# RWKV-style attention stage: five-way token mixing and decay products placed on paired array tiles, with PSUM banks and issue order reassigned

## The edit

- The first mixing product gives 128 of its 160 hidden rows. The other 32, padded with 32 zero columns to 64, are made next to the 64 rows of the decay's hidden layer, each in one half of bank X1 (64-column tiles of the array); one tanh covers both, where there were two.
- The decay logits and the fifth mixing factor both read that 128-row tile, one from each half (64-row tiles), into X2 and X1. The values move to X0. The waits of the X banks follow.
- The values are read in order by the product of the states, and the regrouping of columns moves to VectorE's masking read of X2.
- The second halves of the spread keys: on ScalarE from step 2 of the group to the end of the group before, on VectorE from step 3 to step 1. The fifth factor moves from step 2 to step 3, the dispatch of group n - 2 from step 3 to step 5 behind the scaling of the keys, except in the last group.
- On GpSimd the norm of a group precedes the scatter of the group before it; at the end the norm of group 6 stands between the two halves of the scatter of group 5.

```diff
@@ -179,9 +179,8 @@
         vr = sb("vr", [P, GT])
         xin = sb("xin", [P, GTOK])
         hid1 = sb("hid1", [P, GTOK])
-        hid2 = sb("hid2", [D_MIX, GTOK])
         xf = [sb(f"xf{i}", [P, GTOK]) for i in range(NF)]
-        hdec = sb("hdec", [D_DECAY, GTOK])
+        hdec = sb("hdec", [P, GTOK])
         ew = sb("ew", [P, GTOK])
...
-        s_kx = sem("lion_keys_spread")
+        s_kx = [sem(f"lion_keys_spread_{i}") for i in range(2)]
...
             for f in range(NF):
-                r = D_MIX * (f % 4)
+                r = D_MIX * f if f < 4 else D_DECAY
                 sp.dma_start(maa_w2[r:r + D_MIX, f // 4, :], w["maa_w2"][f]).then_inc(s_w, 16)
...
 
             def mix_hidden(k):
                 pe.wait_ge(s_xin, k + 1)
-                mm(X1, maa_w1[:, 0:P], xin[:], start=True, stop=True)
-                mm(X0[0:D_MIX, :], maa_w1[:, P:P + D_MIX], xin[:], start=True, stop=True).then_inc(s_h, 1)
+                mm(X1, maa_w1[:, 0:P], xin[:], start=True, stop=True).then_inc(s_h, 1)
 
             def first_factors(k):
                 pe.wait_ge(s_ht, k + 1)
@@ -367,26 +366,30 @@
                     rows = slice(D_MIX * f, D_MIX * f + D_MIX)
                     mm(bank_f, maa_w2[rows, 0, :], hid1[rows, :], start=True, stop=True).then_inc(s_mm, 1)
 
-            def last_factors(k):
+            def next_factors(k):
                 if k >= 2:
                     pe.wait_ge(s_lnv, k - 1)
                 mm(X2, maa_w2[2 * D_MIX:3 * D_MIX, 0, :], hid1[2 * D_MIX:3 * D_MIX, :], start=True, stop=True).then_inc(s_mm, 1)
                 pe.wait_ge(s_xf, NF * k + 1)
                 mm(X0, maa_w2[3 * D_MIX:P, 0, :], hid1[3 * D_MIX:P, :], start=True, stop=True).then_inc(s_mm, 1)
+
+            def decay_hidden(k):
+
                 pe.wait_ge(s_xf, NF * k + 2)
-                mm(X1, maa_w2[0:D_MIX, 1, :], hid2[:], start=True, stop=True).then_inc(s_mm, 1)
-
-            def decay_and_values(k):
+                mm(X1[0:D_DECAY, :], dec_w1[:], xf[0][:], start=True, stop=True, skip_group_check=True)
+                mm(X1[D_DECAY:P, :], maa_w1[:, P:P + 2 * D_MIX], xin[:], start=True, stop=True,
+                   skip_group_check=True).then_inc(s_hd, 1)
+
+            def logits_and_values(k):
+
+                pe.wait_ge(s_hdt, k + 1)
                 pe.wait_ge(s_xf, NF * k + 3)
-                mm(X2[0:D_DECAY, :], dec_w1[:], xf[0][:], start=True, stop=True).then_inc(s_hd, 1)
-                pe.wait_ge(s_xf, NF * k + 5)
+                mm(X2, dec_w2[:], hdec[0:D_DECAY, :], start=True, stop=True).then_inc(s_wd, 1)
+                mm(X1, maa_w2[D_DECAY:P, 1, :], hdec[D_DECAY:P, :], start=True, stop=True).then_inc(s_mm, 1)
+                pe.wait_ge(s_xf, NF * k + 4)
                 for t in range(GT):
-                    i = mm(X1[:, t * P:(t + 1) * P], xf[2][:, t * P:(t + 1) * P], wT[:, 2, :], start=True, stop=True)
+                    i = mm(X0[:, t * P:(t + 1) * P], xf[2][:, t * P:(t + 1) * P], wT[:, 2, :], start=True, stop=True)
                 i.then_inc(s_v, 1)
-
...
             def gate(k):
                 if k >= 2:
@@ -394,9 +397,9 @@
                 mm(X2, wT[:, 3, :], xf[4][:], start=True, stop=True).then_inc(s_g, 1)
 
             def keys(k):
+                pe.wait_ge(s_xf, NF * k + 5)
+                mm(X1, wT[:, 1, :], xf[1][:], start=True, stop=True)
                 pe.wait_ge(s_vt, k + 1)
-                mm(X1, wT[:, 1, :], xf[1][:], start=True, stop=True)
-                pe.wait_ge(s_ew, k + 1)
                 mm(X0, wT[:, 0, :], xf[3][:], start=True, stop=True).then_inc(s_rk, 1)
...
-                    i = mm(X2[:, t * P:(t + 1) * P], kt[:, t ^ 1, :], by_group(vt[:, t ^ 1, :]), start=True, stop=True)
+                    i = mm(X2[:, t * P:(t + 1) * P], kt[:, t ^ 1, :], vt[:, t ^ 1, :], start=True, stop=True)
...
@@ -423,6 +426,8 @@
 
             def project_out(n):
                 pe.wait_ge(s_yn, n + 1)
+                if n + 2 < NG:
+                    pe.wait_ge(s_ew, n + 3)
                 for t in range(GT - 1):
                     i = mm(X2[:, t * PE8:(t + 1) * PE8], yn[:, t * P:(t + 1) * P], woe[:], start=True, stop=True)
                 i.then_inc(s_o, 1)
...
                 if m % 4 == 0:
-                    pe.wait_ge(s_kx, 4 * n + 2 * (m // 4) + 2)
+                    pe.wait_ge(s_kx[m // 4], 2 * n + 2)
...
                         elif m == 2:
-                            last_factors(n + 1)
+                            next_factors(n + 1)
+                            decay_hidden(n + 1)
                         elif m == 3:
-                            decay_and_values(n + 1)
-                        elif m == 4:
-                            decay_logits(n + 1)
+                            logits_and_values(n + 1)
                         elif m == 5:
...
-            for a in (c0[:, 0:2], c1[:, 0:2], c2[:, 0:1], pad[:], vr[:], base[1][:, 0:4]):
+            for a in (c0[:, 0:2], c1[:, 0:2], c2[:, 0:1], pad[:], vr[:], base[1][:, 0:4],
+                      maa_w1[:, NF * D_MIX:6 * D_MIX]):
                 nc.gpsimd.memset(a, 0.0).then_inc(s_zero, 1)
 
-            def scatter(n):
+            def scatter(n, picks=(0, 1)):
 
                 b = n % 2
                 pool.wait_ge(s_slot, n + 1)
-                for k in range(2):
+                for k in picks:
...
-            for n in range(NG):
+            for n in range(NG - 1):
+                if n:
+                    norm(n - 1)
                 if n >= 2:
                     scatter(n - 2)
                 if n:
-                    norm(n - 1)
                     nc.gpsimd.drain()
+            scatter(NG - 3, (0,))
+            norm(NG - 2)
+            scatter(NG - 3, (1,))
+            nc.gpsimd.drain()
             scatter(NG - 2)
             norm(NG - 1)
             nc.gpsimd.drain()
...
-                i.then_inc(s_kx, 1)
+                i.then_inc(s_kx[half], 1)
 
             def mix_hidden(k):
                 act.wait_ge(s_h, k + 1)
-                op(hid1[:], X1, ACT.Tanh)
-                op(hid2[:], X0[0:D_MIX, :], ACT.Tanh).then_inc(s_ht, 1)
-
-            def decay_and_values(k):
+                op(hid1[:], X1, ACT.Tanh).then_inc(s_ht, 1)
+
+            def decay_hidden(k):
                 act.wait_ge(s_hd, k + 1)
-                op(hdec[:], X2[0:D_DECAY, :], ACT.Tanh).then_inc(s_hdt, 1)
+                op(hdec[:], X1, ACT.Tanh).then_inc(s_hdt, 1)
+
+            def values(k):
                 act.wait_ge(s_v, k + 1)
                 if k:
                     act.wait_ge(s_vd[(k - 1) % 2], 16 * ((k - 1) // 2) + 16)
-                op(vt[:].rearrange("p t c -> p (t c)"), X1, ACT.Copy).then_inc(s_vt, 1)
+                op(vt[:].rearrange("p t c -> p (t c)"), X0, ACT.Copy).then_inc(s_vt, 1)
...
-                op(ew[:], X0, ACT.Exp, bias=decay[:, 0:1]).then_inc(s_ew, 1)
+                op(ew[:], X2, ACT.Exp, bias=decay[:, 0:1]).then_inc(s_ew, 1)
...
-                    if m == 2:
-                        spread(n, 1)
-                        if n >= 2:
-                            top_exps(n - 2)
+                    if m == 2 and n >= 2:
+                        top_exps(n - 2)
                     if more:
                         if m == 0:
                             mix_hidden(n + 1)
+                        elif m == 2:
+                            decay_hidden(n + 1)
                         elif m == 3:
-                            decay_and_values(n + 1)
-                        elif m == 4:
                             decay_exp(n + 1)
+                            values(n + 1)
                         elif m == 5:
                             decay_factors(n + 1)
                         elif m == 6:
@@ -722,6 +732,7 @@
                         elif m == 7:
                             gate(n + 1)
                             key_rows(n + 1)
+                            spread(n + 1, 1)
                     elif m == 7:
...
@@ -753,6 +766,7 @@
         @block.vector
         def _(dve):
             v = nc.vector
+            v.memset(maa_w2[D_DECAY + D_MIX:P, 1, :], 0.0).then_inc(s_fz, 1)
             dve.wait_ge(s_w, NW)
             dve.wait_ge(s_zero, NZ)
             own = Steps(s_dve)
@@ -817,8 +831,10 @@
 
             def state_mask(k):
                 dve.wait_ge(s_stp, k + 1)
-                v.tensor_tensor(st[k % 2][:], X2.rearrange("p (t c) -> p t c", t=GT),
-                                C["same8"].unsqueeze(1).broadcast_to([P, GT, P]), ALU.mult).then_inc(s_st, 1)
+                v.tensor_tensor(st[k % 2][:].rearrange("p t (g j) -> p t g j", g=4),
+                                X2.rearrange("p (t j g) -> p t g j", t=GT, g=4),
+                                C["same8"].rearrange("p (g j) -> p g j", g=4).unsqueeze(1).broadcast_to([P, GT, 4, 32]),
+                                ALU.mult).then_inc(s_st, 1)
 
             def gated(n):
 
@@ -913,18 +929,20 @@
                         if n >= 2:
```

(49 more changed lines are left out.)

## What the kernel has to compute

```
dxprev = _bidir_shift(x) - x
xxx = jnp.tanh((x + dxprev * time_maa_x) @ time_maa_w1)          # 128 -> 5 * 32
mm = jnp.einsum('btfm,fmd->fbtd', xxx.reshape(Bn, Tn, 5, D_MIX), time_maa_w2)
mw, mk, mv, mr, mg = (mm[0], mm[1], mm[2], mm[3], mm[4])
xw = x + dxprev * (time_maa_w + mw)
xk = x + dxprev * (time_maa_k + mk)
...
xg = x + dxprev * (time_maa_g + mg)
r = xr @ W_r.T
k = xk @ W_k.T
v = xv @ W_v.T
g = jax.nn.silu(xg @ W_g.T)
w = time_decay + jnp.tanh(xw @ time_decay_w1) @ time_decay_w2    # 128 -> 64 -> 128
y = _lion_attention(to_h(r), to_h(k), to_h(v), -jnp.exp(to_h(w)))
...
# then: normalise y by head, times g, @ W_o.T, residual, layer norm, router
```

## Baseline

| | |
|---|---|
| median of three runs | 1102.63 us (1100.96 to 1105.45) |
| profiled execution | 1100.3 us, span 1098.3 us |
| mean granted TensorE clock | 0.904 |
| TensorE matmul busy, whole span | 908.6 us (83%) |
| VectorE busy, whole span | 748.1 us (68%) |
| ScalarE busy, whole span | 556.2 us (51%) |
| GpSimd busy, whole span | 453.0 us (41%) |
| score copies of the attention stage (L701) | 64, the first at 44.1 us, the last at 305.4 us |
| row scatters of the attention stage (L593) | 64, the last at 343.9 us |

### Profiler output for the unedited kernel

How to read it: one execution, slowest core, us unless ns; L and a number is a source line. 1 busy time by engine, 2 the same in 40 slices (tenths; PEclk the granted TensorE clock), 3 DMA queues, 4 the chain that set the end, 5 groups by cost and what they waited for, 6 DMA issues and landing times. The chain is left out here.

```text
span 1098.3 us, 34218 instructions
## 1 busy us (share of the span) xinstructions
PE 908.6 (83%) x12773; PEld 644.6 (59%) x12774; DVE 748.1 (68%) x2246; ACT 556.2 (51%) x1120; POOL 453.0 (41%) x579
## 2 busy tenths in 40 slices
PE   8899999999952999996788969578998987419995
PEld 4466667666621989895344447365565553218884
DVE  3568888898544555554688888913788888735664
ACT  1456666666520555453466853244455554316663
POOL 1001135543473444443377630021135445645776
PEclk7799999999975999999799989868999997758998
DMA  3011112226112311221533233122122243012120
GB/s 92 21 40 44 37 50 61 70 51 216 35 42 65 101 58 56 58 57 45 122 90 75 52 84 107 78 71 71 41 61 60 65 136 112 13 51 51 51 58 17
DMA packets 122117, 73.15 MB, mean 67 GB/s; under 512 B 63363, under 2 KB 108521, under 8 KB 121600
## 3 DMA queue, kind: packets, MB, share of 16 engines
q1 hardware_dynamic: 113648, 57.80, 19.7%
q0 software_dynamic: 6656, 12.70, 3.3%
q10 hardware_dynamic: 1680, 0.80, 0.3%
HBM read 42.69 MB, written 27.51 MB: 64 GB/s over the span
## 5 line engine op out<-in xcount | busy, mean ns | idle before, releaser
L1154 ACT ACTIVATE bx_h<-bx_up,bx_cur 128x128 f32<-128x128 f32 x288 | 82.1, 368 | 98.8 <-PE bx_up L1125 95.3
L593 POOL DMA_INDIRECT regions_b<-a_xo,a_seat x64 | 66.0, 1031 | 128.9 <-DVE a_seat L891 111.8
L1083 POOL DMA_INDIRECT chosen_b<-bx_ys,bx_to x72 | 74.0, 1028 | 92.3 <-DVE bx_ys L1197 69.5
L701 ACT ACTIVATE a_at<-a_scores 128x1024 f32<-128x1024 f32 x64 | 65.7, 1026 | 58.5 <-PE a_scores L463 57.1
L1125 PE MATMUL bx_up<-bx_xT,bx_cur 128*128 128x128 f32 x576 | 82.3, 287 | 2.0 <-issue 0.4
L1107 PE MATMUL bx_down<-bk_w,bx_h 128*128 x576 | 82.1, 286 | 0.3 <-ACT bx_h L1154 0.3
L1125 PEld LDWEIGHTS bx_up<-bx_xT,bx_cur 128*128 128x128 f32 x576 | 71.1, 194 | 11.2 <-DVE bx_cur L1170 5.3
L1107 PEld LDWEIGHTS bx_down<-bk_w,bx_h 128*128 128x128 f32 x576 | 69.7, 191 | 3.5 <-issue 0.5
L1170 DVE TENSOR_SCALAR bx_cur<-bk_w 128x516 f32 x72 | 31.3, 434 | 53.0 <-issue 50.3
L1359 PE MATMUL c_bank<-c_xT,c_wc 128*128 128x512 f32 x128 | 60.8, 619 | 6.7 <-DVE keep_attn L1549 5.9
L458 PE MATMUL a_scores<-a_rk,a_kx 32*128 32x128 f32 (+3 forms) x1024 | 57.7, 290 | 5.4 <-DVE a_kx L769 4.5
(11 more groups left out here) (443 smaller groups left out, 2457.9 us busy)
## 6 DMA issues: line engine op xcount, KB each, us to landing
bx_xs<-regions_b SPq DMA_DIRECT2D x72, 65.0 KB, 1.8
bk_w<-in_b_w SPq DMA_DIRECT2D x16, 256.0 KB, 5.6
space<-in_d_w SPq DMA_DIRECT2D x16, 256.0 KB, 5.8
c_part<-chosen_b SPq DMA_DIRECT2D x15, 256.0 KB
dx_xs<-regions_d SPq DMA_DIRECT2D x40, 65.0 KB, 1.9
a_xp<-in_a_xT SPq DMA_DIRECT2D x8, 256.0 KB
a_xr<-in_x SPq DMA_DIRECT2D x8, 256.0 KB
lion_values<-a_vt SPq DMA_DIRECT2D x8, 256.0 KB, 3.4
```

Source lines behind the costliest of these rows:

```text
L593: nc.gpsimd.indirect_dma_start(route["regions"], bass.IndirectOffsetOnAxis(ap=seat[b][:, k, t:t + 1], axis=0), xo[b][k][:, t, :], None).th ...
L701: op(at[m % 2][:], S4[:, :, 0:320].rearrange("p g (q k) -> p g q k", q=2)[:, :, :, 0:P], ACT.Copy).then_inc(s_ata, 1)
L1083: nc.gpsimd.indirect_dma_start(dest, bass.IndirectOffsetOnAxis(ap=to[u][:, 0:1], axis=0), ys[u][:], None, bounds_check=dest.shape[0] - 1, ...
L1154: i = op(h[u % 2][:, f, :], BU[u % 2][:, f * P:(f + 1) * P], act_fn, bias=cur[u % 2][:, FC * P + f:FC * P + f + 1])
```

## On the chip

The edit saved 1.8% of the run time.

The changed kernel takes 1081.55 us (median of ten runs, 1079.01 to 1086.65), the kernel before in the same series 1100.7 us (ten runs, 1097.28 to 1107.09). The ratio is 0.9822, 95% interval 0.9797 to 0.9847: faster by 1.8%, about 19 us. The profiled execution has a span of 1077.2 us, 21.1 us less than the 1098.3 us of before.

A forecast was written before the change was run, and what follows sets the result against it. TensorE was taken to bound the steps of a middle group (31.7 of 33.0 us), VectorE close behind. Gains of 16 us in seven groups, 2 in the prologue and 2 at the end sum to 20 us: 1083 us, from 1074 to 1095.

The forecast's parts named there:

- TensorE's saving: Middle group: 3.2 us less TensorE work, from two products at 1.2 us each and ordered reading at 0.8 us.
- a floor that did not bind: Middle group: VectorE loses no work, so its 29.1 us become the floor; a group of about 30.7 us expected.
- The two pairs: TensorE's paired products in each group: they overlap on their tiles, as four 32-column tiles run nearly at once.
- Each of the two products: TensorE, each group: narrow mixing product (9.7 us in eight groups) and fifth factor (9.9 us) removed, 1.2 us each.
- Reading the values in order: The states' product on TensorE: from 16.6 us towards 10.2 us, 0.8 us a group.
- A group was to go from 33.0 to 30.7 us: Middle groups of the attention stage: 2.3 us less each, 16 us over seven groups.
- The prologue: Serial chain ahead of the groups: loses about 2 us.
- Half a scatter less ahead of a norm: Last group, GpSimd: frees about 4 us before VectorE's final diagonal work, about 2 us left at the end.
- The sum of 20 us: Whole kernel: 16 us over seven groups, 2 us in the prologue and 2 us at the end.
- The rival, a crowded VectorE that gives all back: VectorE's chain to the next scores grows about 1 us a group, nothing won: 1110 us; chance of slower 0.03.
- pairs that do not overlap: Part of the rival, on TensorE: the 64-wide pairs do not overlap, so nothing is won, 1110 us.

## Looking back

### Why the prediction was right

The forecast was 1083 us (1074 to 1095) and faster by over 0.5%; measured were 1081.55 us against 1100.7 us. A group here is 512 tokens, worked through in eight steps. In each step TensorE makes a tile of scores, ScalarE copies it, and VectorE overwrites its diagonal blocks (the diagonal work), for which TensorE's next scores wait.

The main cause: TensorE bounds a middle group, and it has less to do there. Its busy time fell from 32.61 to 30.52 us, 2.1 us, and the group from 33.87 to 31.89 us, 2.0 us. Of the 2.1 us about 1.3 are two products of 512 columns that now run on the other half of the array beside products that were there anyway, and 0.8 are the product that now reads the values in order. The test: with two full-length products put back (1.9 us of TensorE's busy time in a group) and nothing else altered, a middle group returned from 31.89 to 33.81 us and the kernel to 1097.2 us, 15.6 us of the 19 us (14.5 us by the ratios to the kernel before, each in its own series). As more was put back than the pairs had taken away, their own share is less. An estimate is 13 us: the 12.8 us that seven groups lost in that run, times 1.3/1.9, and 4 us in the prologue.

The new order on VectorE has no gain of its own that was shown, but one of its two moves is needed. The change also put VectorE's work on the fifth factor into step 3 of the group. With the pairs kept and the spread keys (the keys laid out by head for the scores) and the dispatch (which works out where the rows of an earlier group go among the experts) back in that same step, the kernel took 1095.8 us: VectorE had 5.9 us of work between two diagonal works (4.5 us before the change, when the fifth factor stood a step earlier), TensorE waited 2.0 us each time, and its clock fell after the wait. With only the dispatch back a middle group took 31.4 us, with only the spread keys back 32.2 us.

The number came out by luck in part: TensorE's saving was put too high (3.2 us a group, 2.1 measured), and a floor that did not bind cut it down to nearly the right size. Point by point:

- The two pairs were to overlap on their tiles, as narrow tiles did before. Right. The partners start 0.01 us apart and a pair takes as long as one product. The new forms, two 64-column and two 64-row tiles, had been inferred from 32-wide ones.
- Each of the two products was to give back 1.2 us a group, with the ordered reading 3.2 us of TensorE's work. This is the step that failed: 2.1 us. The narrow mixing product took 1.0 us of its own (215.05 to 216.02 us in group 5 of before). The fifth factor's product (L377) took only about 0.5 us, since it already ran beside others on different row tiles, from the second half of the fourth factor's (L375) on and into the scores (L458), as TensorE's timeline of before shows (start us, duration us):

```profile
223.15 0.59 PE L375 MATMUL a_free<-a_hid,a_maa_w 32*128 32x512 f32 x1
223.31 1.12 PE L377 MATMUL a_free<-a_hid,a_maa_w 32*128 32x512 f32 x2
224.09 0.51 PE L458 MATMUL a_scores<-a_rk,a_kx 32*128 32x64 f32 x8
```

From the start of the third and fourth factors' products (222.61 us) to these scores it is 1.48 us, where a pair of the changed kernel delays the next scores by 1.01 us (204.69 to 205.70 us); the difference is the 0.5 us, an estimate. The line's busy sum, 9.9 us in eight groups, counts the shared time too.
- Reading the values in order was to take their product from 16.6 to 10.2 us, 0.8 us a group. Right in busy time, 10.2 us. Read by group again, a middle group was 0.55 us longer, so only part of the 0.8 us reached it. The Trainium skill, "SBUF — State Buffer", section "Specifications (TRN2)", says that each access which crosses to a new 16-byte line pays a penalty; the trace agrees: at a step of 16 bytes an instruction took 405 ns, in order 307 ns.
- A group was to go from 33.0 to 30.7 us, 2.3 us less, 16 us over seven. Right in size: 33.87 to 31.89 us in the middle and 15.0 us over seven. The group had been read too short from a window of 33.0 us that was not cut at its ends.
- VectorE's 29.1 us of work were to be the floor. That is not what stopped the gain. VectorE is busy for 29.5 of 31.9 us, but its sum does not set the group; what matters is how much of it stands between two diagonal works. With the dispatch alone moved from step 5 of the group back to step 3, a group took 31.39 us with 29.1 us of VectorE's work. How 29.1 us of work became a group of 30.7 us the forecast did not say.
- The prologue was to lose about 2 us. Too low: 4.3 to 4.7 us in the runs whose first product ran at the same clock as before, 5.6 us in the profile of the changed kernel, where that product took 1.12 us against 2.07 us. In the prologue TensorE runs mostly at 1.2 GHz (granted 0.52 from 17 to 36 us before the change), where a product of 512 columns takes about 2 us and not the 1.1 us of the middle groups. With the two products' time put back the first score copy came at 43.3 us, 3.9 us later than in a run without them whose first product was as slow (39.4 us).
- Half a scatter less ahead of a norm was to free about 4 us, of which 2 us would be left at the end. The 4 us are there (the norm began 3.8 us earlier than with the scatter whole), the 2 us are not: with the scatter whole again the last scatter came 0.8 us sooner after the last group's start. The 2.4 us gained in the last group come from its own steps; its first alone fell from 4.65 to 2.93 us. The sum of 20 us was met by other terms than forecast: 15.0 us in the groups, 5.6 us ahead of them, 2.4 us in the last one, and 2.0 us lost in a stretch that the change does not touch.
- The rival, a crowded VectorE that gives all back, came true in small: behind the dispatch in its new place TensorE waits 1.0 us, and moving it back saved 0.3 to 0.5 us a group. Its other half, pairs that do not overlap, did not happen.

Not settled: whether the dispatch in its old place would make the whole kernel faster (1078.5 us against 1081.6 us lies within the spread of the runs), what the new order alone would do to the kernel before, and why the clock of the first product is at 1.2 GHz in six of the eight profiled executions and at 2.4 GHz in two.

### What to carry to other kernels

Look for products that use half of the array's rows or columns and give each a partner on the other half: the second then costs no TensorE time, if its operands are ready at the same moment. What a product costs is the time by which it delays the next one in the timeline, not its busy sum: one that already overlaps others gives back less. Where several engines hand a tile round in a fixed cycle, add up an engine's work between two hand-overs, not over the whole loop; two moves that cost nothing singly can overfill one such slot together. To test what a saving is worth, put back only its time as work whose result is written over, and compare the time put back with the time that was removed.

### What the runs showed of the hardware

- With the spread keys and the dispatch back in step 3, TensorE waited 2.0 us in the middle of an otherwise dense group, and in every such group the granted clock fell behind the wait: 0.73 over the next step in group 3; in group 4, where TensorE resumed at 191.57 us, 0.50 or 1.2 GHz from 193.0 to 196.0 us and 1.00 again from 196.5 us. The next step took 1.4 to 2.6 us more than the 4.81 us of the changed kernel. Waits of 1.0 us mostly passed without a fall (1.00 throughout the middle groups of the changed kernel), but one of 25 did not: with the spread keys back, the clock was at 0.53 from 163.4 to 169.7 us, behind a wait of 1.01 us that ended at 160.18 us.
- Two products on different halves of the array, 128 rows by 64 columns or 64 rows by 128 columns each, started 0.01 us apart and took 1.07 and 1.12 us together, as one of the kind alone before the change.
- A float32 product whose moving operand steps by 16 bytes takes 405 ns, in order 307 ns, while VectorE reading PSUM with the same step took 0.68 us against 0.69 us.
